# Softmax row sums in four column tiles on TensorE, with a buffer's clearing waited for later, in a fused attention and expert kernel

## Chip, cores and metric

One core of a Trainium2 chip runs the whole kernel in one launch. The metric is device microseconds for one execution; three runs of the kernel before are known, and one execution was profiled. Engines are named as in the profile: PE (TensorE), DVE (VectorE), ACT (ScalarE), POOL (GpSimd), SP (SyncE, here the DMA queue).

## What is computed

Four residual blocks on x of shape 4 x 512 x 128 in float32: softmax attention, a feed-forward block with 8 experts of which 2 are chosen per token, retention (linear attention with decay), and the same feed-forward block again. The change touches the first. It has 16 heads with a key width of 4 and a value width of 64:

```python
Q = _normalize((x @ W_q.T).reshape(b, t, N_HEADS, D_HEAD))
K = _normalize((x @ W_k.T).reshape(b, t, N_HEADS, D_HEAD))
V = (x @ W_v.T).reshape(b, t, N_HEADS, D_VALUE)
Qn = _normalize(jnp.einsum('bthd,hde->bthe', Q, W_nudge))
scores = jnp.einsum('bqhd,bkhd->bhqk', Qn, K) * SCALE
...
scores = scores + k_bonus.transpose(0, 2, 1)[:, :, None, :]
causal = jnp.triu(jnp.ones((t, t), dtype=bool), k=1)
scores = jnp.where(causal[None, None], -jnp.inf, scores)
attn = jax.nn.softmax(scores, axis=-1)
out = jnp.einsum('bhqk,bkhv->bqhv', attn, V).reshape(b, t, N_HEADS * D_VALUE)
return out @ W_out.T
```

## The kernel before

Each engine runs one long list of instructions in the order in which the code issues them; semaphores join the lists. The list of an engine is never reordered by a planner, so what stands first in the code waits first.

*Projection phase* (`proj_pe`, `proj_act`, `proj_pool`, `proj_dve`). A batch is 4 tiles of 128 tokens. POOL raises the variances to a power for the layer norm (`power_pool`, L234), once for the first batch's four tiles and once for the other twelve; DVE turns that into a shift (L716) and tells ACT (`ln_ready`), and ACT scales x (`scale_x`, L572). PE transposes and projects (L484, L491), ACT copies the projections out (`copies`, L584 and L585), and DVE normalises queries and keys, a long list per batch (`main`, from the reduction L734 on). The operands of the scores lie in `qs` and `ks`, in slots of 32 columns of which most stay zero. DVE clears `qs` (L710) and fills three columns with ones (L779); POOL clears `ks` in one go (L660), fills its ones (L662) and raises `k_cleared`. ACT writes the operands into their slots in `place_parts` (L606) and waits for `k_cleared` ahead of everything else that it does in its batches, in front of the first `scale_x`. Behind the clearing POOL clears a `blank` tile and prepares small tables (L665 to L670), and SP uses the blank tile for two big transfers that zero the experts' rows in DRAM.

*Attention stage* (`attn_pe`, `attn_act`, `attn_pool`, `attn_dve`). There are 16 steps, one for each batch and group of four heads, and two pairs of heads `p` in each: 32 periods. In a period PE computes scores (L811) for the next pair and weighted values (`average`, L823) for this one; ACT takes exponentials (L907); POOL masks the diagonal blocks (L947) and adds the first two key blocks (L954) into `first_two`; DVE adds the other two (`sums`, L992 and L995), so that row sums need 128 columns from `probs` and 384 from `first_two`. `denominators` (L835) then multiplies these by a matrix of ones: the output of head i of the pair lies on 64 rows of PSUM bank 5 (`DNB`), each row the same 512 sums, in two column tiles of 64. float32 matmuls are two instructions each in the trace. DVE's `norm` waits for it (`denned`), transposes the bank in blocks of 32 x 32 (L978), so that each partition holds the sums of 16 tokens in every 32nd column, takes their reciprocals (L980), spreads them over 32 columns and transposes back (L982), and multiplies the averages by them into `ot` (L987), which PE projects (`project`, L845). DVE's order in a step is written out by hand:

```python
sums(s, 0)
sums(s, 1)
if s < STEPS - 1:
    operands(s + 1)
norm(s, 0, s == 0)
sums(s, 2)
sums(s, 3)
...
norm(s, 1, s == 0)
```

Where the dots stand, and behind the last line, DVE has the routing of the batch before (layer norm, picking of experts, slots) in the steps from the fifth on. PE's order in a step: scores and averages of the pair in turn, `denominators`, a `project`, then the same for the other pair; in the third step of a batch it also transposes and scores for the routing (L381, L392).

Behind the attention stage come the expert blocks and the retention, which the change leaves as they are.

## Time and profile before

| | |
|---|---|
| median of 3 runs | 685.27 us (683.83 to 688.17) |
| profiled execution | 682.83 us, its span 681.1 us |
| TensorE clock granted, mean over the span | 0.932 |
| PE matmuls busy | 564.7 us (83%) |
| DVE busy | 426.1 us (63%) |
| POOL busy | 370.1 us (54%) |
| ACT busy | 296.1 us (43%) |
| chain that ended last | PE 49%, DVE 26%, issue 7%, POOL 5% |

The span is the time from the first to the last instruction of the program. Busy shares are means over stages that differ; the chain that ended last is followed back from the last instruction, at each step to what released it. Ends of matmuls are modelled, so they can overlap the next one's start.

### The profile page before, as it was taken

To read this page: it belongs to the slowest core of one execution; us is meant where nothing else is said; L and a number is where in the kernel's file an instruction comes from. 1 tells how busy PE (TensorE), PEld (TensorE's weight loads), DVE (VectorE), ACT (ScalarE), POOL (GpSimd) and SP (SyncE) were. 2 spreads that over 40 slices of the span, in tenths; PEclk is the share of its full clock that TensorE was granted. 3 is DMA by queue.
4 is the path that set the end of the run, shared out by engine and by line. 5 is a ranking of instruction groups with operands and counts; after the bars stand their busy time and mean duration, and the time that the engine had idled before them with its cause. 6 is when DMAs were issued, how large, how long until landed. Compare 5 with 4: busy or idle time off the path is not lost.

```text
span 681.1 us, 13977 instructions
## 1 busy us (share of the span) xinstructions
PE 564.7 (83%) x3882; PEld 357.6 (53%) x3883; DVE 426.1 (63%) x1244; ACT 296.1 (43%) x777; POOL 370.1 (54%) x567
## 2 busy tenths in 40 slices
PE   0778689999989889988859999988788978599990
PEld 0433233444444444445539888345445766398880
DVE  6478865778778878866545554365456666355543
ACT  1578434444536336441425555125424325155550
POOL 6377546767657776873444556322223466445560
PEclk9989898999989899997989999999979578899995
DMA  8999300000000000000112222400000011122226
GB/s 298 382 379 377 140 0 1 1 1 1 1 1 6 9 13 9 9 13 12 33 46 76 77 75 62 131 1 1 2 0 2 17 32 43 49 73 77 77 59 196
DMA packets 40357, 47.43 MB, mean 70 GB/s; under 512 B 4464, under 2 KB 27632, under 8 KB 40048
## 3 DMA queue, kind: packets, MB, share of 16 engines
q1 hardware_dynamic: 35696, 37.30, 16.7%
q0 software_dynamic: 4608, 9.48, 4.1%
q8 instruction: 26, 0.43, 0.3%
q14 instruction: 27, 0.22, 0.1%
HBM read 16.16 MB, written 30.60 MB: 69 GB/s over the span
## 4 chain that ended last, share of the span: by engine, by line
PE 49%; DVE 26%; issue 7%; POOL 5%; DVEq 4%; DMA 3%; ACT 2%; POOLq 1%; SPq 1%; ACTq 0%
PE bank L1295 13%; PE bank L1303 5%; PE bank L823 5%; PE bank L835 4%; POOL slot_rows L464 3%; PE bank L1661 3%; PE bank L845 2%; DVE first_two L995 2%; DVE o L982 2%; DVE ot L987 2%; PE bank L1287 2%; PE bank L811 2%; DVE o L978 2%; PE bank L1103 2%; PE bank L1674 1%
## 5 line engine op out<-in xcount | busy, mean ns | idle before, releaser
L907 ACT ACTIVATE probs<-bank 128x512 f32<-128x512 f32 (+1 forms) x192 | 88.6, 524 | 111.7 <-PE bank L811 111.6
L1216 POOL DMA_INDIRECT results<-big,homes x80 | 76.6, 958 | 76.3 <-ACT big L1358 75.7
L947 POOL TENSOR_SCALAR_AFFINE_SELECT probs<-probs 128x128 f32<-128x128 f32 (+1 forms) x192 | 68.4, 373 | 58.0 <-ACT probs L907 56.0
L1295 PE MATMUL bank<-big,probs 128*128 128x128 f32 x640 | 93.7, 291 | 1.5
L823 PE MATMUL bank<-probs,big 128*64 128x256 f32 (+3 forms) x512 | 90.3, 454 | 0.0
L1295 PEld LDWEIGHTS bank<-big,probs 128*128 128x128 f32 x640 | 80.6, 198 | 11.2 <-issue 5.7
L954 POOL TENSOR_TENSOR first_two<-probs 128x384 f32<-128x384 f32 x64 | 63.1, 1006 | 6.3 <-issue 6.3
L1350 ACT ACTIVATE big<-bank 128x256 f32<-128x256 f32 x80 | 30.7, 384 | 68.7 <-PE bank L1295 68.7
L1377 DVE COPY homes<-big 128x1 int32 (+1 forms) x80 | 12.3, 154 | 68.9 <-PE bank L1287 68.9
L1592 POOL TENSOR_SCALAR_AFFINE_SELECT big<-big 128x512 f32<-128x512 f32 x32 | 20.0, 648 | 56.1 <-ACT big L1780 56.0
L1303 PE MATMUL bank<-wfo,big 128*128 x320 | 48.7, 276 | 0.4 <-DVE big L1383 0.4
L845 PEld LDWEIGHTS bank<-wo,ot 128*128 128x128 f32 x256 | 34.7, 211 | 19.5 <-issue 18.3
L1303 PEld LDWEIGHTS bank<-wfo,big 128*128 128x128 f32 x320 | 42.0, 192 | 0.7 <-issue 0.7
L845 PE MATMUL bank<-wo,ot 128*128 128x128 f32 x256 | 41.1, 309 | 1.0 <-DVE ot L987 1.0
L823 PEld LDWEIGHTS bank<-probs,big 128*64 128x64 f32 x512 | 28.5, 136 | 23.5 <-issue 15.1
L474 PE MATMUL bank<-wv,cst 128*128 128x512 f32 x84 | 40.0, 615 | 0.0
L464 POOL DMA_INDIRECT slot_rows<-big,slots x32 | 31.4, 981 | 14.8 <-ACT big L444 7.7
L978 DVE STREAM_TRANSPOSE o<-bank 128x512 f32<-128x512 f32 x32 | 22.9, 715 | 26.0 <-PE bank L835 25.8
L464 POOL DMA_INDIRECT slot_rows<-qks,slots x32 | 31.0, 968 | 14.0 <-issue 8.9
L992 DVE TENSOR_TENSOR first_two<-first_two,probs 128x256 f32<-128x256 f32 x64 | 33.2, 519 | 7.7 <-POOL first_two L954 5.0
L811 PEld LDWEIGHTS bank<-qkt 32*128 32x128 bf16 x256 | 9.6, 91 | 52.3 <-ACT probs L907 46.0
L811 PE MATMUL bank<-qkt 32*128 32x512 bf16 (+3 forms) x256 | 34.3, 305 | 1.4 <-ACT probs L907 1.4
(239 smaller groups left out, 1136.6 us busy)
## 6 DMA issues: line engine op xcount, KB each, us to landing
slot_rows<-blank SPq DMA_DIRECT2D x2, 9804.0 KB, 43.5
big<-slot_rows SPq DMA_DIRECT2D x80, 64.5 KB
qks<-results SPq DMA_DIRECT2D x16, 256.0 KB, 4.5
wff<-in_ffn_in SPq DMA_DIRECT2D x1, 2304.0 KB, 12.2
results<-big,homes POOLq DMA_INDIRECT x80
wfo<-in_ffn_out SPq DMA_DIRECT2D x1, 1152.0 KB, 12.7
x<-in_x_in SPq DMA_DIRECT2D x4, 256.0 KB, 3.6
out<-x SPq DMA_DIRECT2D x4, 256.0 KB, 2.9
```

Source lines behind the costliest of these rows:

```text
L464: nc.gpsimd.indirect_dma_start(xg[f][:, :], bass.IndirectOffsetOnAxis(slots[:, c:c + 1], 0), rows_of[f][t // TT][:, k, t % TT, :], None)\
L474: nc.tensor.matmul(bank[7][:, :], ident, wv[:, 0:512], start=True, stop=True)
L811: last = te.matmul(SB[(2 * c + i) % 3][:, off:off + T - k * P], qkt[row, 1, k * P:(k + 1) * P], qkt[row, 0, k * P:T], start=True, stop=True)
L823: te.matmul(OB[p][DV * i:DV * (i + 1), k * P:T], Vs[:, s, k, 2 * p + i, :], probs[:, 2 * p + i, BLK[k]:BLK[k] + T - k * P], start=(k == 0) ...
L845: last = te.matmul(PJB[:, t * P:(t + 1) * P], ot[:, p, t * P:(t + 1) * P], wo[:, 2 * g + p, :], start=(g == 0 and p == 0 and t == 0), stop ...
L907: se.activation(probs[:, 2 * p + i, 512 * c:512 * c + WIDTH[c]], SB[(2 * c + i) % 3][:, 0:WIDTH[c]], ACT.Exp).then_inc(S["expd"], 1)
L947: last = ge.affine_select(out=blk, in_=blk, compare_op=ALU.is_ge, fill=0.0, base=0, pattern=[[0, n], [1, P]] if n > 1 else [[1, P]], chann ...
L954: ge.tensor_tensor(first_two[:, g, :], probs[:, g, P:T], probs[:, g, BLK[1]:BLK[1] + T - P], ALU.add)\
L978: ve.transpose(turned_den, DNB[:, :]).then_inc(S["den_used"], 1)
L1216: nc.gpsimd.indirect_dma_start(yg[f][:, :], bass.IndirectOffsetOnAxis(homes[:, j:j + 1], 0), ys[:, j % NB, :], None).then_inc(stored_y[j % ...
L1295: last = te.matmul(MID[k][:, c * P:(c + 1) * P], wst[:, k, c * P:(c + 1) * P], xT[:, k, :], start=True, stop=True)
L1303: last = te.matmul(OUTB[k % 2][:, 0:D], hid[:, k, c * P:(c + 1) * P], wfo[:, w, c, :], start=(c == 0), stop=(c == 1))
```

## The change

Two parts. First, `k_cleared` is waited for in `place_parts` of the first batch. POOL prepares the blank tile and its tables first, clears `ks` in two halves, and raises the other batches to the power between these. Second, `denominators` uses four column tiles of 32: head i's first 256 tokens on one quarter of the partitions, its last 256 on the next, so that the bank has 256 columns. `norm` transposes these, takes reciprocals of each quarter (32 partitions, 8 elements) and writes each twice, into its own quarter and into the neighbour's, so that `rec` again has all 16 for each head.

```diff
@@ -595,8 +595,10 @@
                     last.then_inc(S["v_out"], 1)
 
             act.sem_inc(S["sig_used"], 1)
-            act.wait_ge(S["k_cleared"], 1)
+
             def place_parts(b):
+                if b == 0:
+                    act.wait_ge(S["k_cleared"], 1)
                 act.wait_ge(S["k_parts"], b + 1)
                 for dst, own, where in ((qs, 0, ((0, 3, 4), (12, 2, 4), (20, 1, 4))),
                                         (ks, J * DK, ((4, 3, 8), (8, 2, 8), (0, 1, 4)))):
@@ -657,11 +659,6 @@
             ge.memset(halves[:, 0:1], -0.5)
             pool.drain()
             power_pool(pool, range(TT), 0)
-            ge.memset(ks.rearrange("p s n -> p (s n)"), 0.0)
-            pool.drain()
-            ge.memset(ks.rearrange("p s (q n) -> p (s q) n", n=SLOT)[:, :, 27:30], 1.0)
-            pool.drain().then_inc(S["k_cleared"], 1)
-            power_pool(pool, range(TT, NT), 1)
             ge.memset(blank[:, :, :].rearrange("p c w -> p (c w)"), 0.0)
             ge.memset(counts[:, 0, :], 0.0)
             pool.wait_ge(S["x_loaded"], 2 * 16)
@@ -669,6 +666,12 @@
             ge.tensor_copy(blank[:, :, D].bitcast(I32), rowno[:, 2 * NT:2 * NT + CW]).then_inc(S["zero_set"], 1)
             ge.tensor_scalar(eoff[:, :], tileno[:, 0:E], float(REG), -1.0, ALU.mult, ALU.add)
             pool.drain()
+            ge.memset(ks[:, 0:STEPS // 2, :].rearrange("p s n -> p (s n)"), 0.0)
+            power_pool(pool, range(TT, NT), 1)
+            ge.memset(ks[:, STEPS // 2:STEPS, :].rearrange("p s n -> p (s n)"), 0.0)
+            pool.drain()
+            ge.memset(ks.rearrange("p s (q n) -> p (s q) n", n=SLOT)[:, :, 27:30], 1.0)
+            pool.drain().then_inc(S["k_cleared"], 1)
             pool.wait_ge(S["loads_v"], 2 * 16)
 
             for t in range(TT):
@@ -828,12 +831,14 @@
             pe.wait_ge(S["all_summed"], HG * s + 2 * p + 2)
             if 2 * s + p > 0:
                 pe.wait_ge(S["den_used"], 2 * s + p)
-            for n in range(2):
+            for n in range(3):
                 for i in range(2):
                     g = 2 * p + i
-                    at, src = ((0, probs[:, g, 0:P]), (P, first_two[:, g, :]))[n]
-                    last = te.matmul(DNB[DV * i:DV * (i + 1), at:at + src.shape[1]], ones[:, 0:DV], src,
-                                     start=(n == 0), stop=(n == 1))
+                    half, at, src = ((0, 0, probs[:, g, 0:P]), (1, 0, first_two[:, g, P:3 * P]),
+                                     (0, P, first_two[:, g, 0:P]))[n]
+                    row = DV * i + 32 * half
+                    last = te.matmul(DNB[row:row + 32, at:at + src.shape[1]], ones[:, 0:32], src,
+                                     start=(n < 2), stop=(n > 0))
             last.then_inc(S["denned"], 1)
 
         def project(pe, te, s, p):
@@ -971,13 +976,17 @@
 
         def attn_dve(dve):
             dve.sem_inc(S["normed"], 2)
-            turned_den, den_inv = oflat[:, 0:T], oflat[:, T:2 * T]
+            turned_den, den_inv = oflat[:, 0:T // 2], oflat[:, T:2 * T]
 
             def norm(s, p, first=False):
                 dve.wait_ge(S["denned"], 2 * s + p + 1)
-                ve.transpose(turned_den, DNB[:, :]).then_inc(S["den_used"], 1)
-                ve.drain()
-                ve.reciprocal(rec[:, :], turned_den.rearrange("p (j c) -> p j c", c=32)[:, :, 0])
+                ve.transpose(turned_den, DNB[:, 0:T // 2]).then_inc(S["den_used"], 1)
+                ve.drain()
+                n = T // 64
+                for q in range(4):
+                    own = turned_den[32 * q:32 * q + 32, :].rearrange("p (j c) -> p j c", c=32)[:, :, 0]
+                    for to in (q, q ^ 1):
+                        ve.reciprocal(rec[32 * to:32 * to + 32, n * (q % 2):n * (q % 2) + n], own)
                 ve.drain()
                 ve.transpose(den_inv.rearrange("p (j c) -> p j c", c=32),
                              rec[:, :].rearrange("p (j c) -> p j c", c=1).to_broadcast([P, T // 32, 32]))
```

In PE's list, from the end of one `average` to the scores behind the next transposes (step 0, second pair): `probs`, `first_two` and `ones` are the row sums' operands.

Before:

```order
L823 MATMUL bank<-probs,big 64x128 x2
L835 MATMUL bank<-probs,ones 64x128 x2
L835 MATMUL bank<-first_two,ones 64x384 x2
L845 MATMUL bank<-wo,ot 128x128 x4
L799 MATMUL bank<-identb,qks 128x128 x8
```

Now:

```order
L826 MATMUL bank<-probs,big 64x128 x2
L840 MATMUL bank<-probs,ones 32x128 x2
L840 MATMUL bank<-first_two,ones 32x256 x2
L840 MATMUL bank<-first_two,ones 32x128 x2
L850 MATMUL bank<-wo,ot 128x128 x4
L802 MATMUL bank<-identb,qks 128x128 x8
```

Six matmuls stand where four stood, and each is half as wide in output rows; their place in the list is the same.

In DVE's list, one `norm` with the sums on either side; `o` holds what is turned and the inverse, `rec` the reciprocals.

Before:

```order
L1009 COPY qkt<-bank 128x1024
L978 STREAM_TRANSPOSE o<-bank 128x512
L980 RECIPROCAL rec<-o 128x16
L982 STREAM_TRANSPOSE o<-rec 128x512
L987 TENSOR_TENSOR ot<-bank,o 128x512
L992 TENSOR_TENSOR first_two<-first_two,probs 128x256
```

Now:

```order
L1018 COPY qkt<-bank 128x1024
L983 STREAM_TRANSPOSE o<-bank 128x256
L989 RECIPROCAL rec<-o 32x8 x8
L991 STREAM_TRANSPOSE o<-rec 128x512
L996 TENSOR_TENSOR ot<-bank,o 128x512
L1001 TENSOR_TENSOR first_two<-first_two,probs 128x256
```

One reciprocal became eight on a quarter of the partitions each, between the same neighbours.

In POOL's list at the start, from the first power on; `qks` is the tile that holds `ks`.

Before:

```order
L234 TENSOR_TENSOR lninv<-nv,halves 128x4
L660 MEMSET qks 128x8192
L662 MEMSET qks 128x256x3
L234 TENSOR_TENSOR lninv<-nv,halves 128x12
L665 MEMSET blank 128x516
L666 MEMSET counts 128x8
L669 CAST blank<-cst 128x4
L670 TENSOR_SCALAR eoff<-cst 128x8
```

Now:

```order
L234 TENSOR_TENSOR lninv<-nv,halves 128x4
L662 MEMSET blank 128x516
L663 MEMSET counts 128x8
L666 CAST blank<-cst 128x4
L667 TENSOR_SCALAR eoff<-cst 128x8
L669 MEMSET qks 128x4096
L234 TENSOR_TENSOR lninv<-nv,halves 128x12
L671 MEMSET qks 128x4096
L673 MEMSET qks 128x256x3
```

The small operations moved ahead of the clearing, and the second power between its halves.

## Rows read from the trace of the kernel before

**Rows 1.** Busy time by stretch (stretch, its length, PE, PEld, DVE, ACT, POOL, clock, DMA, GB/s):

```profile
97.00:320.00 223.00, 204.93 (x1482) 103.10 (x1481) 166.73 (x384) 98.02 (x224) 150.48 (x275) 0.96 0.02 6
```

**Rows 2.** Timeline of the start, all engines (start us, length us, engine line operation):

```profile
6.89 1.01 POOL L234 TENSOR_TENSOR lninv<-nv,halves 128x4 f32<-128x4 f32 x1 [4.83 <-DVE nv L227]
...
7.86 6.92 POOL L660 MEMSET qks<- 128x8192 bf16 x1
...
12.50 2.30 DVE L227 TENSOR_SCALAR nv<-mv 128x12 f32<-128x12 f32 x1
...
16.19 1.65 ACT L572 ACTIVATE xn<-x,shift,lninv 128x128 f32<-128x128 f32 x4 [8.74 <-POOLq L663]
16.28 2.27 POOL L234 TENSOR_TENSOR lninv<-nv,halves 128x12 f32<-128x12 f32 x1 [0.18 <-issue]
...
19.48 0.20 POOL L670 TENSOR_SCALAR eoff<-cst 128x8 f32<-128x8 f32 x1
...
19.69 3.78 PE L491 MATMUL bank<-wproj,xnT 128*128 128x256 f32 x8 [0.69 <-ACT xnT L565]
...
23.50 0.33 ACT L584 ACTIVATE probs<-bank 128x192 f32<-128x192 f32 x1 [2.34 <-PE bank L491]
...
25.64 0.95 DVE L734 TENSOR_REDUCE probs<-probs 128x192 f32<-128x768 f32 x1 [5.75 <-ACT probs L585]
```

**Rows 3.** Waits (engine line waited for: us in total, times, longest us):

```profile
DVE o L978 <- PE bank L835: 25.8, 24, 2.9
...
PEld bank L835 <- DVE first_two L995: 18.5, 15, 2.4
```

**Rows 4.** Timeline of the attention stage, DVE and PE, one period:

```profile
131.69 0.47 DVE L995 TENSOR_TENSOR first_two<-first_two,probs 128x128 f32<-128x128 f32 x1
...
132.46 0.39 PE L835 MATMUL bank<-probs,ones 128*64 128x128 f32 x4
...
133.54 0.72 DVE L978 STREAM_TRANSPOSE o<-bank 128x512 f32<-128x512 f32 x1 [0.78 <-PE bank L835]
...
135.46 0.69 DVE L987 TENSOR_TENSOR ot<-bank,o 128x512 f32<-128x512 f32 x1
...
137.79 0.33 DVE L995 TENSOR_TENSOR first_two<-first_two,probs 128x128 f32<-128x128 f32 x1
...
138.18 0.44 PE L835 MATMUL bank<-probs,ones 128*64 128x128 f32 x4
138.45 0.81 PE L835 MATMUL bank<-first_two,ones 128*64 128x384 f32 x4
```

**Rows 5.** Timeline, PE, starts of row sums in two periods of the third steps:

```profile
187.09 0.44 PE L835 MATMUL bank<-probs,ones 128*64 128x128 f32 x4
...
298.75 1.06 PE L392 MATMUL bank<-wr,big 128*128 128x8 f32 x8
299.74 0.44 PE L835 MATMUL bank<-probs,ones 128*64 128x128 f32 x4
```

**Rows 6.** Timeline, DVE, a late norm, and two operations parted by drains:

```profile
163.52 0.70 DVE L978 STREAM_TRANSPOSE o<-bank 128x512 f32<-128x512 f32 x1
...
313.74 0.19 DVE L307 TENSOR_TENSOR tmpe<-tmpe,cst 128x32 f32<-128x32 f32 x1
314.01 0.18 DVE L310 TENSOR_REDUCE best<-tmpe 128x4 f32<-128x32 f32 x1
```

**Rows 7.** Timeline, PE, retention: matmuls in four column tiles of 32:

```profile
461.37 1.08 PE L1674 MATMUL bank<-big,probs 128*32 128x128 f32 x32
```

**Rows 8.** Timeline, DVE, projection phase: two operations of 256 elements, no drain between:

```profile
32.01 0.42 DVE L747 TENSOR_TENSOR o<-probs 128x256 f32<-128x256 f32 x1
32.35 0.42 DVE L748 SCALAR_TENSOR_TENSOR o<-probs 128x256 f32<-128x256 f32 x1
```

**Rows 9.** Groups by line, DVE (count, busy us, mean ns of one, idle before):

```profile
L980 DVE RECIPROCAL rec<-o 128x16 f32<-128x16 f32 x32 | 8.1, 254 | 2.9
...
L326 DVE TENSOR_TENSOR counts<-counts 128x8 f32<-128x8 f32 x8 | 1.4, 172 | 1.0 <-issue 0.4
```

## Prediction

> **What bounds the kernel now.** I read the stretch of the attention stage first [rows 1], then the start in order of time [rows 2], then the table of waits [rows 3], then single periods of the stage [rows 4 to 6].
>
> The attention stage, 97 to 320 us, is a third of the span. PE is busy 204.9 of its 223 us and DVE 166.7 [rows 1]. That looks like a stage paced by PE, but busy shares don't say which wait ends last. The stage holds 32 periods of some 7 us, one for each step and pair of heads, each with one set of row sums (`denominators`, L835) on PE and one `norm` on DVE. Two waits face each other in [rows 3]: DVE's first transpose (L978) waits for L835 in 24 of the 32, 25.8 us, and PE's weight load for L835 waits for DVE's sums (L995) in 15, 18.5 us. That is one loop through both engines: row sums on PE, norm on DVE, sums of the next two heads on DVE, next row sums on PE.
>
> [Rows 4] show one turn. The sums end at 132.16, PE starts L835 at 132.46, DVE transposes from 133.54 (0.72), takes reciprocals, spreads them, multiplies (0.69), and adds for the next heads until 138.12. PE starts the next row sums at 138.18, 0.06 later. From 133.54 to 138.12 DVE has no hole of over 0.1 us: all of that is on the path, and so are the 1.08 us of row sums from 138.18 to 139.26.
>
> I sorted all starts of L835 by their distance from the end of L995. The first opens the stage. Of the 31 others 20 start within 0.12 us of it (15 of them wait, [rows 3]): DVE sets those. Four have 0.3 us as at 132.46, of which 0.24 is slack; one has 0.55; six have 0.97 to 1.77, and PE sets them (187.09 is the first, 299.74 the last, [rows 5]). In eight periods DVE has routing work before norm and comes later than the row sums (as at 163.52 in [rows 6], where the transpose waits for nothing); six of the 20 follow such a norm.
>
> **The change part by part.** *The start.* ACT waits 8.74 us for POOL's clearing of `ks` before it scales the first batch at 16.19 [rows 2], though only `place_parts` needs it. After the change it can start behind POOL's first power (7.90) and a shift of 0.2, near 8.2, 8 us earlier. What is late next is the second scaling, which needs the second power. POOL does the blank tile's operations first, 1.1 us (in before from the power's end at 18.55 to 19.68), then half of the clearing (3.46, half of 6.92), to 12.5. DVE's L227 took 2.30 beside the clearing and ended with it; now it starts as the half ends, so 12.7. The power (2.27) runs to 15.0, the shift to 15.2, the scaling (1.65) to 16.9. PE's projection is done by then: it ran 3.50 behind the first scaling's start for 3.78 us, so from 11.7 to 15.5. ACT's copies took 2.14 from 23.50 to DVE's reduction at 25.64, the head of the chain through this phase; now that stands at 19.0. DVE's own filling with ones may be held by the second half of the clearing until 18.5, which is just ahead, so I take 19.2. SP's two zeroing transfers go out sooner, behind the loads in the same queue; nothing in the phase waits for them. **Term: -6.4**, with 0 (something else holds the reduction) and -8.0 (the whole advance) as ends.
>
> *Row sums on PE.* Before: two column tiles, each with two instructions of 128 and two of 384 columns, 1024 a tile, in 1.08 us [rows 4]. After: four tiles with 512 each. The nearest row is L1674, four tiles of 32 columns with eight instructions of 128 each, 1024 a tile, in the same 1.08 us [rows 7]: the time goes by the columns of one tile. The first 256 a tile take 0.39 to 0.44 with their way through the array [rows 4], so the other 768 some 0.67 and 256 of them 0.22: after the change 0.39 to 0.44 and 0.22, 0.64 in all, **0.44 less**. If the tiles ran in two pairs it would save nothing; that is a rival. Where PE waits for L995, all 0.44 count. Where PE sets the period, the step from 64-column to 32-column tiles is new: at 299.74 PE goes from full-width to 64-column tiles and starts 0.07 before its predecessor's modelled end [rows 5], so a step shows no hole; I take 0.1 for it and -0.33 there. The Trainium skill says (TensorEngine Tiling (Array Packing), Key Properties) that changing the tiling mode drains the engine. By it, too, the sum loses only that 0.1 in the periods that PE sets.
>
> *Norm on DVE.* The first transpose shrinks from 512 to 256 columns: 0.69 [rows 4] and 0.42 [rows 8] are multiplications and additions of these widths, so -0.27. The one reciprocal becomes eight of 32 x 8, each quarter of the partitions written twice, once at home and once in its neighbour. One of 16 elements takes 0.254, an addition of eight 0.172 [rows 9]; I take 0.205 for a reciprocal of eight, about halfway. How close they follow is the main unknown. Short end: instructions without a drain overlap by 0.08 (32.01 with 0.42, and the next at 32.35, [rows 8]), so eight take 7 x 0.125 + 0.205 = 1.08. Long end: instructions parted by a drain start 0.08 after the one before (313.74 and 314.01, [rows 6]), so 7 x 0.28 + 0.205 = 2.17. No row of before shows one that begins on other partitions than its predecessor. All rows at the short end keep theirs; seven of the eight change their input's or their output's quarter. I take them end to start, 8 x 0.205 = 1.64, in kind nearer to the rows that can't overlap, but without a drain instruction between them.
>
> The Trainium skill says (VectorE: DVE Perf Modes, Two Vector instructions with no wait between them) that an instruction which starts on another quadrant than the last one read or written is held until every earlier one has finished. No row of before shows it. By it seven of the eight are held and the sum is the one below; without it, it is rival 1.
>
> Norm thus grows by 1.64 - 0.25 - 0.27 = 1.12 (short end 0.56, long end 1.65). In a period whose norm had waited for the row sums the loop changes by 1.12 - 0.44 = +0.68. Where norm came late anyway, the earlier row sums don't help: +1.12.
>
> *Sum over the stage.* 14 periods that DVE sets: 14 x 0.68 = 9.5. Six behind a late norm: 6 x 1.12 = 6.7. Four with slack: 4 x (0.68 - 0.24) = 1.8. One with 0.49 of slack: 0.2. Six that PE sets: 6 x -0.33 = -2.0, their slack swallows the rest. The last norm is late too, and the end of the stage hangs on it: +1.1. **Term: +17.3**; by the same sum +2.8 at the short end and +31 at the long end. Nothing behind the stage is touched. A risk without a term: PE's granted clock is 0.96 in the stage [rows 1], and longer waits may lower it.
>
> **Sum:** -6.4 + 17.3 = +11. The profiled execution took 682.83 us around a span of 681.1, so 693.8; it lies 2.4 below the median of the runs, 685.27, and on that scale the forecast is 696.3.
>
> **The rivals.**
> 1. *The reciprocals overlap.* Eight in 1.08 us: norm +0.56, loop +0.12 or +0.56, stage +2.8, in all -3.6: 681.7. If a reciprocal of eight is as short as 0.172 and overlaps, eight take 0.82, norm +0.30, loop -0.14, the stage about -3.5, in all -9.9: 675.4. For it: every unwaited pair of instructions overlaps. Against it: they all keep their partitions. The loop gets shorter if all eight take under 0.44 + 0.27 + 0.25 = 0.96 us.
> 2. *PE paces the stage after all.* 32 x -0.33 = -10.6, with the start -17: 668. For it: 92% busy. Against it: the 18.5 us of waits, and no hole in DVE's part of [rows 4].
> 3. *The advance at the start is lost* to the second half of the clearing or the later power: the stage's +17.3 alone, 702.6.
> 4. *The four tiles run in two pairs*, and the row sums stay at 1.08: 0.44 more in the 18 periods whose norm waited, 0.33 in the six, some +10: 706.
>
> **How the numbers follow.** Forecast 0.55, a tenth of it under +1%; rival 1 0.27 (0.17 within 1%, 0.10 faster); rival 2 0.07; rival 3 0.06; rival 4 0.05. A measurement of this kernel tells about 1% (6.9 us) from no change. Faster: 0.10 + 0.07 = 0.17. Within 1%: 0.17 + 0.06 = 0.23. Slower: 0.49 + 0.11 = 0.60. The range reaches down into rival 1, to 677, between its two figures, and up to the long end of the spacing (31 - 6.4 = 24.6, so 710). The forecast's own range is 690 to 710.
>
> **What would show it.** Right: eight reciprocals spread over 1.5 us or more; from the first transpose to the multiply's end 3.7 us where it was 2.6; PE's weight load of the row sums waiting for DVE in more than 20 periods, over 30 us in all; row sums near 0.64; ACT's first scaling near 8.2 and DVE's reduction near 19.2. Wrong: eight reciprocals in under 1 us, or row sums that start behind their predecessors without a wait for DVE in most periods.

## Result and the profile after

The changed kernel takes 712.65 us (median of four runs, 708.76 to 715.12) where the kernel before takes 684.67 in the same comparison: 1.039 times as long, with an interval of 1.033 to 1.046. 696.3 had been forecast, with a range of 677 to 710: the direction was right, the size was not, and the range missed. The profiled execution took 711.68 us, its span 709.8.

The start went as worked out, a little short: DVE's L227 ended at 13.58 where 12.7 had been forecast, and the second power and DVE's reduction came later by about as much. Timeline of the kernel after, ACT, POOL and DVE (start, length, engine line operation, idle before and releaser), to be read against [rows 2]:

```profile
7.77 0.52 POOL L662 MEMSET blank<- 128x516 f32 x1
...
8.12 1.65 ACT L572 ACTIVATE xn<-x,shift,lninv 128x128 f32<-128x128 f32 x4 [1.04 <-DVE shift L719]
9.07 3.51 POOL L669 MEMSET qks<- 128x4096 bf16 x1
13.41 0.17 DVE L227 TENSOR_SCALAR nv<-mv 128x12 f32<-128x12 f32 x1
13.67 2.27 POOL L234 TENSOR_TENSOR lninv<-nv,halves 128x12 f32<-128x12 f32 x1 [1.09 <-DVE nv L227]
...
19.88 0.95 DVE L737 TENSOR_REDUCE probs<-probs 128x192 f32<-128x768 f32 x1 [2.60 <-ACT probs L585]
```

ACT scales at 8.12 (8.2 forecast), and DVE's reduction stands at 19.88 where it stood at 25.64. The first row sums of the stage come at 104.5 us where they came at 109.8: 5.3 earlier. This figure is uncertain by some us: in the twelve profiles with the early start the first row sums stand between 101.6 and 104.5, in the two without it at 109.8 and 107.2.

One norm, and the row sums ahead of it. Timeline of the kernel after, DVE and PE, against [rows 4]:

```profile
131.65 0.30 PE L840 MATMUL bank<-probs,ones 128*32 128x128 f32 x2 [0.71 <-DVE first_two L1004]
...
131.90 0.40 PE L840 MATMUL bank<-first_two,ones 128*32 128x128 f32 x6
...
132.37 0.45 DVE L983 STREAM_TRANSPOSE o<-bank 128x256 f32<-128x256 f32 x1 [0.17 <-PE bank L840]
132.91 1.65 DVE L989 RECIPROCAL rec<-o 32x8 f32<-32x8 f32 x8
134.64 0.71 DVE L991 STREAM_TRANSPOSE o<-rec 128x512 f32<-128x512 f32 x1
135.43 0.69 DVE L996 TENSOR_TENSOR ot<-bank,o 128x512 f32<-128x512 f32 x1
```

The row sums run from 131.65 to 132.30, 0.65 (1.08 before; 0.64 forecast). The eight reciprocals spread over 1.65 (1.64 forecast). From the first transpose to the multiply's end it is 3.75 (3.7 forecast). So each operation costs what had been worked out. Group of the reciprocals by line, kernel after (count, busy us, mean ns of one, idle before):

```profile
L989 DVE RECIPROCAL rec<-o 32x8 f32<-32x8 f32 x256 | 49.8, 195 | 5.9
```

One takes 195 ns, and they start 0.205 apart, each behind its predecessor's end.

The waits, to be read against [rows 3]; table of waits of the kernel after:

```profile
PEld bank L840 <- DVE first_two L1004: 47.3, 24, 4.5
...
DVE o L983 <- PE bank L840: 15.6, 24, 1.9
...
PE bank L404 <- DVE either L320: 3.5, 3, 2.0
```

PE's weight load waits for DVE 24 times, 47.3 us, where it was 15 times and 18.5 us (more than 20 and over 30 had been named as the sign). And the windows of the stage, against [rows 1] (stretch, its length, PE, PEld, DVE, ACT, POOL, clock, DMA, GB/s):

```profile
97.00:343.00 246.00, 199.43 (x1588) 104.64 (x1587) 200.26 (x600) 96.25 (x221) 151.02 (x273) 0.91 0.02 6
```

PE has about the work it had, DVE 33.5 us more, and the granted clock is 0.91 where it was 0.96. From the start of the first row-sum instruction to the start of the last the stage takes 231.8 us, 204.2 before: **+27.7**, where the forecast's terms for these 31 periods add to +16.2. With -5.3 ahead of them and +6.4 behind (367.1 to 373.5; +1.1 had been forecast there) this is the whole change of the span, +28.8.

The largest single loss is the 24th period (from the 24th row sums to the 25th), 11.91 us long where it was 6.98. Timeline of the kernel after, PE, DVE and POOL in it:

```profile
269.04 1.08 PE L826 MATMUL bank<-probs,big 128*64 128x512 f32 x4
...
273.05 1.94 POOL L959 TENSOR_TENSOR first_two<-probs 128x384 f32<-128x384 f32 x2 [0.24 <-issue]
...
273.45 0.64 DVE L312 TENSOR_TENSOR pick<-tmpe,best 128x32 f32<-128x32 f32 x1
274.17 0.87 DVE L320 TENSOR_TENSOR either<-pick 128x32 f32<-128x32 f32 x1
275.09 0.41 PE L404 MATMUL bank<-either,cst 128*128 128x32 f32 x2 [1.99 <-DVE either L320]
...
276.79 2.05 PE L850 MATMUL bank<-wo,ot 128*128 128x128 f32 x8
...
280.17 1.98 PE L826 MATMUL bank<-probs,big 128*64 128x512 f32 x4
```

PE waits 1.99 for the routing's picks, which stand in DVE's list behind the longer norms. Two of the picks' operations also run beside POOL's additions: L312 and L320 take 0.64 and 0.87 here, 0.24 and 0.41 before. Behind that wait the same four instructions of the weighted values take 1.98 at 280.17 that took 1.08 at 269.04. Windows of 4 us there show why (same columns):

```profile
269.00:273.00 4.00, 3.79 (x36) 1.45 (x34) 3.46 (x10) 2.75 (x6) 2.16 (x6) 1.00 0.00 0
273.00:277.00 4.00, 2.01 (x15) 1.91 (x12) 3.41 (x11) 0.02 (x1) 2.93 (x3) 0.83 0.06 19
277.00:281.00 4.00, 4.00 (x20) 2.77 (x22) 3.46 (x14) 1.26 (x5) 0.00 (x0) 0.50 0.00 0
```

PE had been half idle, and then it works without a hole at a granted clock of 0.50, the lower of its two levels. By the trace's records of the clock, 37.5 us of the stage pass at that level, 13.7 before. So there were two suspects for the missing 11.5 us (27.7 less 16.2): PE's clock, and DVE's list.

### The profile page after: what moved, and what is told of

It is laid out like the page before. It is cut to its first block, busy times and chain, and to the rows that moved or that the text cites. A ratio compares the mean times of both kernels' runs of the same rounds, so it can differ in the third digit from the quotient of the medians.

```text
span 709.8 us, 14459 instructions
## 1 busy us (share of the span) xinstructions
PE 569.4 (80%) x4010; PEld 365.5 (51%) x4011; DVE 460.2 (65%) x1468; ACT 296.4 (42%) x777; POOL 371.4 (52%) x568
## 3 DMA queue, kind: packets, MB, share of 16 engines
q1 hardware_dynamic: 35696, 37.30, 16.2%
## 4 chain that ended last, share of the span: by engine, by line
PE 43%; DVE 31%; issue 8%; DVEq 6%; POOL 4%; DMA 3%; ACT 3%; SPq 1%; POOLq 1%; ACTq 0%
PE bank L1304 12%; DVE rec L989 5%; PE bank L1312 5%; PE bank L826 3%; DVE first_two L1004 3%; DVE o L991 3%; POOL slot_rows L464 3%; PE bank L1670 3%; DVE ot L996 3%; PE bank L840 3%; DVEq L1003 2%; DVE first_two L1001 2%; PE bank L1296 2%; PE bank L850 2%; PE bank L1683 1%
## 5 line engine op out<-in xcount | busy, mean ns | idle before, releaser
L826 PE MATMUL bank<-probs,big 128*64 128x256 f32 (+3 forms) x512 | 94.6, 472 | 0.0
L989 DVE RECIPROCAL rec<-o 32x8 f32<-32x8 f32 x256 | 49.8, 195 | 5.9
L840 PE MATMUL bank<-probs,ones 128*32 128x128 f32 x128 | 14.2, 303 | 41.6 <-DVE first_two L1004 41.6
L850 PE MATMUL bank<-wo,ot 128*128 128x128 f32 x256 | 44.8, 328 | 2.2 <-DVE ot L996 2.1
L850 PEld LDWEIGHTS bank<-wo,ot 128*128 128x128 f32 x256 | 37.9, 227 | 9.4 <-issue 7.1
L464 POOL DMA_INDIRECT slot_rows<-big,slots x32 | 32.0, 1000 | 17.1 <-ACT big L444 10.0
```

Source lines behind the costliest of these rows:

```text
L464: nc.gpsimd.indirect_dma_start(xg[f][:, :], bass.IndirectOffsetOnAxis(slots[:, c:c + 1], 0), rows_of[f][t // TT][:, k, t % TT, :], None)\
L826: te.matmul(OB[p][DV * i:DV * (i + 1), k * P:T], Vs[:, s, k, 2 * p + i, :], probs[:, 2 * p + i, BLK[k]:BLK[k] + T - k * P], start=(k == 0) ...
L850: last = te.matmul(PJB[:, t * P:(t + 1) * P], ot[:, p, t * P:(t + 1) * P], wo[:, 2 * g + p, :], start=(g == 0 and p == 0 and t == 0), stop ...
L989: ve.reciprocal(rec[32 * to:32 * to + 32, n * (q % 2):n * (q % 2) + n], own)
```

## The experiments

Times are medians; a ratio is to the kernel before, run on the same chip. "Stage" is from the start of the first row-sum instruction to the start of the last in the profiled execution (204.2 before, 231.8 after), "half clock" the time in it at a granted clock of 0.50 (13.7 and 37.5). Line numbers shift by a few from kernel to kernel.

**The start alone.** The kernel before with POOL's clearing and ACT's wait as after.

```diff
-            act.wait_ge(S["k_cleared"], 1)
+                if b == 0:
+                    act.wait_ge(S["k_cleared"], 1)
```

> The kernel before with only the clearing of ks moved; row sums and norm as before. Theory: the advance of 5.3 us with which the changed kernel reaches its first scores is carried to the end, 679.3 against 684.7. Rival: it is given back in the attention stage or later, where PE and DVE wait for each other anyway: 684 to 685.

678.44 us, ratio 0.990 (0.983 to 0.996); stage 204.2. The start's part is a gain of its own, and the stage doesn't feel it.

**The tiles alone.** The changed kernel with the clearing put back, the reverse of that edit and of POOL's.

```diff
+            act.wait_ge(S["k_cleared"], 1)
...
-                if b == 0:
-                    act.wait_ge(S["k_cleared"], 1)
```

> The changed kernel with the clearing of ks and its wait put back where they were before; the column tiles stay. Theory (the two parts add): the start gives back 5.3 us, so the first row sums stand at 109.8 us and the time is 718 (712.65 + 5.3), ratio 1.047; the periods are those of the changed kernel, the wait of PE's weight load for DVE 45 to 50 us. Rival (the early start is itself behind part of the stage's loss, because POOL's later power or SP's transfers push work into the stage): 703 to 709, with the stage some 10 us shorter than in the changed kernel.

720.59 us, ratio 1.056 (1.045 to 1.067); stage 235.1. The first row sums came at 107.2, earlier than expected; PE's weight load waits 46.1 us, as expected. The parts add, within what such runs can tell; the stage is no shorter without the early start, so that rival falls.

**One reciprocal in place of eight.** Four column tiles as after, but one instruction, which writes a quarter's own half twice; the neighbour's half of the sums is left out.

```diff
-                n = T // 64
-                for q in range(4):
...
-                        ve.reciprocal(rec[32 * to:32 * to + 32, n * (q % 2):n * (q % 2) + n], own)
+                own = turned_den.rearrange("p (k j c) -> p k j c", k=1, c=32)[:, :, :, 0]
+                ve.reciprocal(rec[:, :].rearrange("p (k j) -> p k j", k=2), own.to_broadcast([P, 2, T // 64]))
```

> The changed kernel with one reciprocal of 128 x 16 in norm, which takes each quarter's own half twice; the neighbour's half is left out, so half of the averages are divided by sums of other tokens. Theory (the eight reciprocals lengthen DVE's loop, the column tiles shorten it): norm 2.35 us instead of 3.74, row sums 0.64, the loop 0.7 shorter than before where DVE sets it, PE sets most periods, time 668 to 674. Rival (the column tiles themselves cost PE more than they save, by changes of tile shape or by the clock): 680 or more.

660.71 us, ratio 0.966 (0.960 to 0.972), below what was expected; norm 2.35, stage 190.8. Between this kernel and the changed one only the reciprocals differ: norm by 1.39, the stage by 41.0 us, so the eight reciprocals are behind the whole loss, and the rival that the tiles themselves cost PE more than they save falls. The stage grows by 29.5 us for each microsecond of norm. Of its 31 periods 27 are longer; the 13th and the 29th, which PE sets, stay at 6.70, and two are shorter (the 16th by 1.53).

**Eight that stay in one quarter.** The last kernel with seven more reciprocals of 32 x 8, all from and to the first quarter, into a spare tile.

```diff
+                for k in range(7):
+                    ve.reciprocal(more[0:32, 8 * k:8 * k + 8],
+                                  turned_den[0:32, :].rearrange("p (j c) -> p j c", c=32)[:, :, 0])
```

> As the kernel with one reciprocal, and behind it seven more of 32 x 8 that all read and write the first quarter of the partitions, into a buffer that nobody reads; the same half is left out. Theory (a reciprocal waits for the one before only if it begins on another quarter): the seven follow each other in 0.115 us (0.195 less the overlap of 0.08), the eight spread over 1.1 us, norm 3.2, time 678 to 690. Rival (reciprocals never overlap): 0.205 us apart, 1.7 in all, norm 3.8, time 705 to 715.

679.60 us, ratio 0.997 (0.993 to 1.001); stage 203.2, norm 2.82 where 3.2 had been expected. Timeline of this run, DVE:

```profile
122.64 0.25 DVE L987 RECIPROCAL rec<-o 128x16 f32<-128x16 f32 x1
122.81 0.56 DVE L989 RECIPROCAL more<-o 32x8 f32<-32x8 f32 x7
123.44 0.71 DVE L992 STREAM_TRANSPOSE o<-rec 128x512 f32<-128x512 f32 x1
```

Seven take 0.56 with 0.14 for one (the trace's mean is 141 ns): 0.07 apart, not 0.205 and not the 0.115 expected. So it isn't the number of instructions alone that costs, but that they change quarter. Norm grows by 0.47 over the run with one reciprocal, the stage by 12.4: 26 us for each microsecond.

**Eight at home.** The start's part alone, with norm's one reciprocal cut into eight, two for each quarter, input and output at home; the row sums stay in two tiles.

```diff
-                ve.reciprocal(rec[:, :], turned_den.rearrange("p (j c) -> p j c", c=32)[:, :, 0])
+                n = T // 64
+                for q in range(4):
+                    own = turned_den[32 * q:32 * q + 32, :].rearrange("p (j c) -> p j c", c=32)[:, :, 0]
+                    for k in range(2):
+                        ve.reciprocal(rec[32 * q:32 * q + 32, n * k:n * k + n], own[:, n * k:n * k + n])
```

> The kernel before with the clearing moved, its row sums in two column tiles, and its one reciprocal cut into eight of 32 x 8, two in each quarter, none to a neighbour; same result. Theory (only a change of quarter makes one wait): spacing alternates between 0.115 within a quarter and 0.205 between quarters, 1.27 us in all, norm 3.6, loop 1.0 longer than before, time 700 to 710. Rival 1 (no overlap at all): 0.205 throughout, 1.65 in all, norm 4.0, 710 to 722. Rival 2 (all overlap when none writes to a neighbour): 1.0 in all, norm 3.4, 695 to 702.

718.68 us, ratio 1.051 (1.045 to 1.057); stage 240.4, half clock 27.3. The time is 9 us above the expectation and inside the range of rival 1, but the spacing is not that rival's. Timeline of this run, DVE:

```profile
121.82 1.11 DVE L987 RECIPROCAL rec<-o 32x8 f32<-32x8 f32 x8
```

Inside the 1.11 the starts stand at 0, 121, 279, 399, 556, 677, 838 and 962 ns: 0.12 within a quarter, while the first still runs (192 ns), and 0.16 to the next quarter, 13 ns behind the end of the last. The spacing follows the quarters. The time doesn't follow the expectation: norm is 0.86 longer than in the run of the start alone (3.47 against 2.61) and the stage 36.2, which is 42 us for each microsecond and more than there are periods. Row sums of up to 1.98 (1.08 at full speed) pointed to the clock again.

**PE kept busy through its waits.** The changed kernel with idle matmuls ahead of PE's wait for the sums, in nine periods.

```diff
-            pe.wait_ge(S["all_summed"], HG * s + 2 * p + 2)
             if 2 * s + p > 0:
                 pe.wait_ge(S["den_used"], 2 * s + p)
+            for _ in range({1: 7, 10: 6, 14: 7, 18: 5, 20: 7, 22: 7, 26: 5, 28: 4, 30: 8}.get(2 * s + p, 0)):
+                te.matmul(DNB[:, 256:512], ident, wo[:, 0:2, :].rearrange("p a d -> p (a d)"), start=True, stop=True)
+            pe.wait_ge(S["all_summed"], HG * s + 2 * p + 2)
```

> The changed kernel with idle float32 matmuls (256 columns each, into the unused half of the row sums' bank, result the same) ahead of PE's wait for the sums, in nine periods with waits of 2 to 4.3 us: 7 in period 1, 6 in 10, 7 in 14, 5 in 18, 7 in 20, 7 in 22, 5 in 26, 4 in 28, 8 in 30. PE then works through those waits. Theory (the excess over the forecast comes from the clock that falls after a long wait of PE): the granted clock in the stage rises from 0.91 to 0.95 or more, the matmuls behind these waits run at their full-speed durations (four instructions of the weighted values 1.08 us and not 1.98), the periods behind them are 0.5 to 2 us shorter, and the time is 703 to 707. Rival (the excess is DVE's longer list, the routing behind the longer norm and its collisions with POOL): the clock rises all the same, the wait is only moved, and the time is 711 to 715.

713.06 us, ratio 1.043 (1.033 to 1.052): no change. Windows of the stage in this run (columns as above; the idle matmuls count as PE's work):

```profile
104.00:340.00 236.00, 205.97 (x1635) 114.12 (x1628) 196.32 (x572) 90.75 (x208) 146.72 (x262) 0.96 0.02 6
```

The clock is 0.96, as before the change, and the stage is no shorter: 236.4. The time at half clock fell from 37.5 to 20.5 us. Periods that PE sets did get shorter (the 15th 9.28 to 6.33, the 21st 8.21 to 6.70), but others grew by more: the 12th 6.36 to 9.17, the 13th 6.70 to 9.08 and the 16th 7.68 to 10.11. In the 12th two of DVE's additions for the sums take 0.92 and 1.21 beside POOL's, 0.33 and 0.62 in the changed kernel; the 13th is at half clock for 5.2 us behind a wait that had not been filled. In the 16th, PE now comes early to the routing's counts. Timeline of this run, PE:

```profile
214.18 0.41 PE L404 MATMUL bank<-either,cst 128*128 128x32 f32 x2 [2.01 <-DVE either L320]
...
217.67 1.92 PE L826 MATMUL bank<-probs,big 128*64 128x512 f32 x4
```

It waits 2.01 for the picks, where the changed kernel has no wait, and works at half clock behind that wait. The edit has a price of its own too: in 17 periods, all without idle matmuls, the row sums start 0.14 to 0.15 behind the sums, where the changed kernel has 0.05, some 1.5 us in all. So my theory that the clock would give the time back fell here, while what the clock costs by itself was not isolated.

**No long wait left.** The same, with three more places filled, two of them ahead of the routing's counts; those two first wait until DVE has read the bank.

```diff
+                    pe.wait_ge(S["den_used"], 2 * s + 2)
+                    for _ in range(3):
+                        te.matmul(DNB[:, 256:512], ident, wo[:, 0:2, :].rearrange("p a d -> p (a d)"), start=True, stop=True)
                     route_count_pe(pe, 0, b - 1, TURN_A)
```

> The run with idle matmuls ahead of PE's waits left three stretches at half clock, behind the waits it had not filled (3.5 us in period 12, 2 us ahead of the routing's counts in periods 15 and 23). Here these are filled too: 6 idle matmuls in period 12, 6 in 28, and 3 ahead of the counts. If the clock cost nothing but was hidden behind DVE's list: the granted clock in the stage is 0.98 or more, the first to the last row sums take 228 to 236 us, and the time is 708 to 714. If the remaining stretches at half clock were what kept the time up: 699 to 706, the stage under 226 us.

719.27 us, ratio 1.051 (1.047 to 1.056), worse than either expected; clock 0.96 where 0.98 had been expected, half clock 17.1 us, stage 240.4. The added wait itself was dear: the 16th and 24th periods, with the counts, took 14.10 and 15.58. The other 29 periods, at full clock throughout, took 210.7, and 212.3 in the changed kernel. So this run doesn't give the clean answer it was made for; it does show that a full clock gained little in 29 of the periods, net of what DVE lost there. It also shows why moving one engine shifts another. Timeline of this run, DVE and POOL:

```profile
209.18 0.18 DVE L303 TENSOR_REDUCE top<-sc 128x4 f32<-128x32 f32 x1
209.21 1.94 POOL L964 TENSOR_TENSOR first_two<-probs 128x384 f32<-128x384 f32 x2 [0.16 <-issue]
...
209.43 0.82 DVE L305 TENSOR_TENSOR tmpe<-sc,top 128x32 f32<-128x32 f32 x1
210.32 0.88 DVE L307 TENSOR_TENSOR tmpe<-tmpe,cst 128x32 f32<-128x32 f32 x1
211.27 0.19 DVE L310 TENSOR_REDUCE best<-tmpe 128x4 f32<-128x32 f32 x1
```

DVE's two operations of 0.19 [rows 6] take 0.82 and 0.88 beside POOL's two additions, and the second ends as POOL's second does (211.15). DVE's instructions in the stage add to 204.2 and 204.4 us in these two runs, 199.6 in the changed kernel, so such collisions used up part of what the clock gave.

**The start alone, PE kept busy.** Idle matmuls in seven periods of the first experiment's kernel, in the same place.

```diff
+            for _ in range({1: 2, 10: 2, 14: 4, 18: 3, 22: 4, 26: 3, 30: 4}.get(2 * s + p, 0)):
```

> The start's part alone (the faster kernel so far, 678.4) with the same idle matmuls ahead of PE's wait for the sums in seven periods with waits of 1 to 2.2 us: 2 in period 1, 2 in 10, 4 in 14, 3 in 18, 4 in 22, 3 in 26, 4 in 30. If the clock is lost behind waits of this length too: the clock in the stage rises from 0.96 to 0.98 or more and the time is 673 to 676. If waits under 2.2 us cost no clock: 678 to 680.

680.74 us, ratio 0.994 (0.988 to 0.999), slightly above both expectations; clock 0.99 in the stage, half clock 3.4 us (10.2 without the filling), stage 204.0. A nearly full clock gives nothing there either.

**Eight at home, PE kept busy.** Idle matmuls in ten periods of that kernel.

```diff
+            for _ in range({1: 6, 10: 4, 12: 4, 14: 6, 18: 4, 20: 4, 22: 6, 26: 4, 28: 4, 30: 8}.get(2 * s + p, 0)):
```

> The run with eight reciprocals at home (718.7, where 700 to 710 had been expected; the row sums in two column tiles) with idle matmuls ahead of PE's waits of 2 us and more: 6 in period 1, 4 in 10, 12, 18, 20, 26 and 28, 6 in 14 and 22, 8 in 30. If the 10 us over the expectation came from PE's clock (its row sums took up to 1.98 there): the granted clock in the stage rises to 0.98 or more and the time is 705 to 712. If they are DVE's: 715 to 721.

712.66 us, ratio 1.044 (1.036 to 1.052); clock 0.97 where 0.98 had been expected, half clock 13.7 us (27.3 without the filling), stage 236.3 (240.4). The median is 6 us lower, between the two expectations, but the two intervals overlap, so the gain isn't shown clear of noise. By periods the profile is plainer: the 2nd went from 8.77 to 6.50 and the 13th, 21st and 29th, which PE sets, from 8.66 to 7.14 each, so there the clock costs; the 16th and the 24th, with the routing's counts, grew from 9.91 and 9.72 to 11.59 and 11.90.

**The multiplication moved.** If DVE's list sets the periods, time taken off it must come back. Norm's last instruction, the multiplication, moves behind the sums of the next two heads, where DVE waits for the row sums anyway; first on the start's part alone.

```diff
                 sums(s, 0)
                 sums(s, 1)
+                if s > 0:
+                    scale(s - 1, 1)
...
                 sums(s, 2)
                 sums(s, 3)
+                scale(s, 0)
```

> The start's part alone (678.4) with norm's last instruction, the multiplication of 0.69 us, moved behind the sums of the next two heads, where DVE waits for PE's row sums anyway (25 us of waiting in the stage); the sums then come 0.69 us earlier. Theory (DVE's list sets the stage, period by period, through the sums that PE waits for): PE's waits for DVE fall from 14.8 us to under 8, DVE's waits for the row sums from 25 to under 12, and the stage loses 4 to 9 us: 670 to 675. Rival (PE paces the stage of this kernel, and DVE's time is spare): 677 to 680.

667.47 us, ratio 0.977 (0.972 to 0.981): **the fastest of the kernels that compute everything**, 45 us below the changed one. Timeline of this run, DVE and PE, to be read against [rows 4]:

```profile
116.56 0.29 DVE L999 TENSOR_TENSOR first_two<-first_two,probs 128x128 f32<-128x128 f32 x1
116.77 0.69 DVE L992 TENSOR_TENSOR ot<-bank,o 128x512 f32<-128x512 f32 x1
...
117.78 0.39 PE L838 MATMUL bank<-probs,ones 128*64 128x128 f32 x4
...
118.86 0.72 DVE L981 STREAM_TRANSPOSE o<-bank 128x512 f32<-128x512 f32 x1 [1.40 <-PE bank L838]
```

The sums end at 116.85 and PE starts the row sums 0.93 later, on its own time; before, 0.06 to 0.3 later. Its waits and its windows:

```profile
DVE o L981 <- PE bank L838: 20.2, 16, 3.1
...
PEld bank L838 <- DVE first_two L999: 6.6, 9, 1.2
```

```profile
102.00:290.00 188.00, 180.93 (x1392) 91.15 (x1388) 149.40 (x353) 90.62 (x208) 141.99 (x262) 1.00 0.02 6
```

PE is busy 181 of 188 us at full clock and hardly waits for the sums; the stage takes 188.8. DVE's waits didn't fall under 12 as expected, because now PE paces, and the stage gained 15, not 4 to 9. The rival, that PE paced the stage already, falls.

**The multiplication moved in the changed kernel.** The same edit, there.

```diff
                 sums(s, 1)
+                if s > 0:
+                    scale(s - 1, 1)
```

> The changed kernel with the same move of the multiplication. Theory (DVE's list sets nearly every period): the row sums take 0.64 and about 0.14 to be seen, the multiplication of 0.69 fills that wait in the periods that have nothing else there, so DVE's waits for the row sums fall from 15.6 us to under 5, the stage from 231.8 to 218 to 224 us, and the time is 699 to 705. Rival (PE's clock sets it): DVE's waits fall as far, but PE's long waits stay with the half clock behind them, and the time is 708 to 713.

696.15 us, ratio 1.017 (1.010 to 1.024): 16.5 us back, somewhat more than expected. Timeline of this run, DVE:

```profile
128.55 0.68 DVE L998 TENSOR_TENSOR ot<-bank,o 128x512 f32<-128x512 f32 x1
129.15 0.67 DVE L1019 COPY qkt<-bank 128x1024 bf16<-128x1024 bf16 x1
129.75 0.43 DVE L983 STREAM_TRANSPOSE o<-bank 128x256 f32<-128x256 f32 x1
130.27 1.65 DVE L989 RECIPROCAL rec<-o 32x8 f32<-32x8 f32 x8
```

DVE now goes from the sums into the next norm without a hole here, and the third to the ninth period, all DVE's, take 5.52 to 5.60 in place of 6.24 to 6.36. Over the stage DVE's waits for the row sums fell to 10.9 us, not under 5. The stage takes 217.9, although 34 us of it are at half clock: the rival, that the clock sets it, is 12 us off.

**The same, PE kept busy.** Idle matmuls in eight periods of the last kernel.

```diff
+            for _ in range({1: 4, 12: 6, 14: 4, 18: 2, 20: 6, 22: 6, 26: 4, 30: 6}.get(2 * s + p, 0)):
```

> The changed kernel with the late multiplication (696.2) with idle matmuls ahead of PE's waits for the sums: 4 in period 1, 6 in 12, 4 in 14, 2 in 18, 6 in 20, 6 in 22, 4 in 26, 6 in 30. Its profile had 34 us of the stage at half clock. If these cost time: the half clock falls to under 15 us and the time is 686 to 692. If DVE's list covers them: 693 to 699.

701.04 us, ratio 1.025 (1.018 to 1.031); half clock 17.1 us (under 15 had been expected), stage 219.4. Above both expectations, and nothing gained. Again the 16th and the 24th period grew, from 6.98 and 8.80 to 11.54 and 11.76, which is 7.5 us; the other 29 lost 5.9 us together. In all five runs with idle matmuls these two periods are longer than in the same kernel without.

## Why the prediction was wrong

**What held.** The start: -6.4 was forecast, the profile shows -5.3 at the first row sums, and alone it measures 0.990 of the time (0.983 to 0.996). The row sums at 0.65, the reciprocals end to start, norm at +1.12: all as worked out, so rivals 1 (overlap), 3 (start lost) and 4 (tiles in two pairs) fall. The eight reciprocals change quarter and stand 0.205 apart with 0.195 each; staying in one quarter they stand 0.07 apart. The Trainium skill says this (VectorE: DVE Perf Modes, Two Vector instructions with no wait between them): an instruction that starts on another quadrant than the one last read or written waits for all earlier ones to finish. That the spacing follows the quarters agrees with it in all three runs; why two within a quarter stand 0.12 apart in one run and 0.07 in another is not settled.

**The step that failed** is the sum over the stage, in the lines that gave periods their own slack: "Four with slack", "One with 0.49 of slack" and above all "Six that PE sets: 6 x -0.33 = -2.0, their slack swallows the rest". By the same classes of periods:

| periods | forecast, us | measured, us |
|---|---|---|
| 20 that DVE sets (14 with 0.68, 6 with 1.12) | +16.2 | +16.3 |
| four with 0.24 of slack | +1.8 | +2.5 |
| one with 0.49 of slack (the 24th) | +0.2 | +4.9 |
| six that PE sets | -2.0 | +3.9 |
| sum of 31 | +16.2 | +27.7 |

The 20 agree as a sum only; single ones lie between -1.3 and +2.1. The six and the one account for 10.6 of the 11.5 us missing. Of the six, three (the 13th, 23rd and 29th) did shorten, by 0.44, 0.24 and 0.45; the 15th, 20th and 21st grew by 2.20, 1.75 and 1.12, and the 24th by 4.94. They have different causes:

- The 15th and the 21st are still PE's: their row sums start 2.68 and 1.23 behind DVE's sums. But PE works at half clock for 9.28 and 3.41 us of them. With the clock kept up they take 6.33 and 6.70, less than the 7.08 and 7.09 of before, as the forecast of -0.33 for each had it. What failed there is that the clock, "a risk without a term", stood in the sum at nothing.
- The 20th became DVE's. In the profile before, PE had been late there behind a stretch at half clock (229.6 to 233.0 us); with the start alone PE waits for DVE there. Its growth is mostly lost time that moved: beside POOL's work DVE's operations took 3.0 us more than their shortest times in the 19th period and 0.2 in the 20th before, 1.0 and 2.2 after. The two periods together grew by 0.41, and +0.35 had been forecast for them.
- The 24th has the wait of 1.99 for the routing's picks (L320 for L404), which the prediction didn't list, and 6.8 us at half clock around and behind it.

Timelines of the 20th period, kernel after (POOL, DVE) and kernel before (DVE):

```profile
245.14 2.12 POOL L959 TENSOR_TENSOR first_two<-probs 128x384 f32<-128x384 f32 x2 [0.24 <-issue]
...
245.16 1.25 DVE L1001 TENSOR_TENSOR first_two<-first_two,probs 128x256 f32<-128x256 f32 x1
246.49 0.92 DVE L1004 TENSOR_TENSOR first_two<-first_two,probs 128x128 f32<-128x128 f32 x1
```

```profile
234.22 0.42 DVE L992 TENSOR_TENSOR first_two<-first_two,probs 128x256 f32<-128x256 f32 x1
234.72 0.29 DVE L995 TENSOR_TENSOR first_two<-first_two,probs 128x128 f32<-128x128 f32 x1
```

**What stands in its place.** Neither a loss nor a gain in one period stays there. What DVE is late by comes out where PE next waits for it, at the next sums or at the routing's picks; a longer wait is followed, in some periods, by half clock; and where PE is early again, the gain goes into the wait for the picks, as in the 16th period with PE kept busy. So the price of norm isn't a term for each period: between runs that differ in norm's reciprocals alone the stage grew by 26, 29.5 and 42 us for each microsecond, with 31 periods.

**The clock** fell from 0.96 to 0.91. Where PE sets a period it costs time, 1.5 to 3 us in those named. Yet four kernels with PE kept busy (0.96 to 0.99 in the stage) were no faster than without, and the fifth was 6 us faster, not clear of noise. Three of these four still had 17 to 21 us at half clock, and the filling has its price, so how the 10.6 us divide between the clock, DVE's longer list and its collisions with POOL can't be read from these runs; taking one away lets the others grow. No run took POOL's additions away.

Rival 2, that PE paces the stage after all, is wrong for the change, but the run with the late multiplication shows how near it was: 0.69 us less of DVE's list ahead of the sums, and PE paces.

**What stays open.** 5.3 us of the loss lie behind the stage, in code that the change leaves as it is. There the profiles differ among themselves (366.5 us in the run of the start alone, 379 in the last), and the time goes roughly with that spent at half clock behind the stage: 58 us with 366.5, 66 with 367.1 (before), 79 with 373.5 (after), 86 with 379. The run with PE kept busy, which has the whole change, has 65 and 367.6. So I can't put them down to the change; why the clock differs there is not shown. The two periods with the routing's counts, the 16th and the 24th, weren't tried with the counts moved in PE's list.

## What to carry to other kernels

When two engines hand work to each other in a loop, slack that one execution shows in one period is not a safe term: here two of seven such periods lost theirs to the clock, one to a collision that moved and one to a wait further down the list. Look also at waits in the loop other than the one that is changed, and give the clock a term where waits get longer. A spread over quarters of the partitions costs end to start, so price it as eight whole instructions, not as eight starts. And look first for what can move into the hole of the wait itself: one multiplication, moved on top of the start's change, gave 11 us and cut the waits of PE's weight load for the sums from 18.7 to 6.6 us.

## What the runs showed of the hardware

DVE's 0.19 us additions with two inputs took 0.82 and 0.88 us beside a POOL addition, while DVE's reduction with one input at 209.18 kept its 0.18. The Trainium skill says (SBUF — State Buffer, Who interferes with whom) that a DVE instruction with two inputs in SBUF contends with a POOL instruction that reads SBUF, and that the order of issue decides who blocks; the rows of the run with no long wait left agree, as POOL's additions start at 209.21 and DVE's first at 209.43. The prediction had no term for this, and DVE's instructions in the stage add to 5 us more when only PE's list is altered.

In the changed kernel's stage, half clock began around waits of PE of 1.99 to 4.3 us, but not at every such wait: those of 2.65 us at 232.65 and 2.15 at 313.63 were followed by full clock. Idle matmuls in the wait kept the clock up (0.92 to 0.96 in the changed kernel's stage, 0.97 to 0.99 in the run of the start alone) without a gain in time there.
